# Turning node states by VectorE blocks and a DRAM bounce in place of the DMA transpose, with a skewed order of layers

### What does this kernel compute?

```python
h = jnp.maximum(_layernorm(x, axis=-1), 0.0)        # x: (64, 128, 128)
A = (adj != 0).astype(x.dtype)                      # adj: (64, 128, 128) int32
for i in range(3):
    m = jnp.einsum('bnd,de->bne', h, weight[i])
    aggr = jnp.einsum('bst,bsd->btd', A, m)
    gi = aggr @ w_ih.T + b_ih;  gh = h @ w_hh.T + b_hh
    i_r, i_z, i_n = split(gi);  h_r, h_z, h_n = split(gh)
    r = sigmoid(i_r + h_r);  z = sigmoid(i_z + h_z)
    n = tanh(i_n + r * h_n)
    h = (1.0 - z) * n + z * h
return x + h
```

### What does the change do?

The DMA transposes go. A turn of a state is now made of a VectorE transpose of 32x32 blocks in both fp16 planes at once, four DMAs that write it to DRAM, and four that read it back in the order of the blocks; for the normalised input one read suffices, and TensorE reads the planes in a strided order. The first five groups' inputs and eight states at the beginning and the end are turned by TensorE in fp16, and VectorE copies them out of PSUM. The order of the items is skewed: layer 1 of a group, layer 2 of the group two before, layer 3 of the group four before. Layer 3 isn't turned: x comes in a second time with the features on the partitions, VectorE adds it, and the result is stored so. The host lays out x, adj, the weights and the output, so that each partition's part of a load is one row; some weight turns in the preparation go with that.

```diff
...
+ORDER = ([(1, 0), (1, 1), (1, 2), (1, 3), (2, 0), (2, 1), (1, 4), (2, 2), (3, 0), (1, 5), (2, 3), (3, 1)]
+         + [i for g in range(6, GROUPS) for i in ((1, g), (2, g - 2), (3, g - 4))]
+         + [(2, GROUPS - 2), (2, GROUPS - 1)] + [(3, g) for g in range(GROUPS - 4, GROUPS)])
...
+TURNED_FIRST = range(5)
+BOUNCED_FIRST = [g for g in range(GROUPS) if g not in TURNED_FIRST]
+BOUNCED_STATES = [(1, g) for g in range(3, GROUPS - 1)] + [(2, g) for g in range(2, GROUPS - 2)]
+TURNED_STATES = [i for i in ORDER if i[0] < LAYERS and i not in BOUNCED_STATES]
...
+FLIP = {(0, g): 6 if g == 5 else AT[1, g] - 4 for g in BOUNCED_FIRST} | {i: AT[i] + 3 for i in BOUNCED_STATES}
+BOUNCES = sorted(FLIP, key=lambda what: (FLIP[what], -what[0]))
...
+        bounce = nc.dram_tensor("bounce", [len(BOUNCES), P, 2 * N], F16, kind="Internal").ap()
...
+        def part0(g, c):
+            return parts[:, 0, g % SLOTS, :].rearrange("p (j c g s) -> p c g j s", j=GPG, c=2, g=GPG)[:, c]
+        def columns0(t):
+            return t.rearrange("p (g j s) -> p g j s", g=GPG, j=GPG)
+        def turned16(c, b):
+            return ps_turn[:, :].bitcast(F16)[:, c * N + b * P:c * N + (b + 1) * P]
...
-            def flip(dst, src, done):
-                sp.dma_start_transpose(dst.rearrange("p (b n) -> p b n", n=P), src).then_inc(done, 16)
...
-            def parts0(group, j):
-                sp.wait_ge(s_nodes0, group + 1)
-                for c in (0, 1):
-                    flip(state16[:, 0, j, c, :], nodes16[:, 0, j, c, :], s_parts0[c][j])
-            def nodes(it):
-                sp.wait_ge(s_hi[it.layer - 1], it.group + 1)
-                flip(nodes16[:, 1, it.j, 0, :], state16[:, 1, it.j, 0, :], s_nodes[0][it.j])
-                sp.wait_ge(s_lo[it.layer - 1], it.group + 1)
-                flip(nodes16[:, 1, it.j, 1, :], state16[:, 1, it.j, 1, :], s_nodes[1][it.j])
...
+            def write_flipped(what):
+                k = BOUNCE_NO[what]
+                sp.wait_ge(s_flip, k + 1)
+                for j in range(GPG):
+                    sp.dma_start(bounce[k].rearrange("(i d) (j x) -> j d i x", i=GPG, j=GPG)[j],
+                                 flipped[j * Q:(j + 1) * Q, k % SLOTS, :].rearrange("d (i x) -> d i x", i=GPG)
+                                 ).then_inc(s_landed[k % SLOTS], 16)
+            def read_back(what):
+                k = BOUNCE_NO[what]
+                layer, g = what
+                sp.wait_ge(s_landed[k % SLOTS], (k // SLOTS + 1) * GPG * 16)
+                if layer == 0:
+                    wait_before(sp, s_kept, done(1, g - SLOTS))
+                    sp.dma_start(parts[:, 0, g % SLOTS, :], bounce[k]).then_inc(landed(what)[0], 16)
+                    return
+                wait_before(sp, s_agg, done(layer + 1, g - SLOTS))
+                dst = nodes[:, layer, g % SLOTS, :].rearrange("p (a j d) -> p j a d", j=GPG, d=Q)
+                for j in range(GPG):
+                    sp.dma_start(dst[:, j], bounce[k].rearrange("p (j a d) -> j p a d", j=GPG, d=Q)[j]
+                                 ).then_inc(landed(what)[0], 16)
...
+            def store(g):
+                sp.wait_ge(s_state, done(LAYERS, g))
+                sp.dma_start(out[:, g, :], result[:, g % SLOTS, :]).then_inc(s_store[g % SLOTS], 16)
...
-            def hidden_part_r(it, first_use):
-                hi, lo = (state16[:, source(it), it.j, c, :] for c in (0, 1))
-                if it.layer == 1:
-                    for c in (0, 1):
-                        pe.wait_ge(s_parts0[c][it.j], (it.batch + 1) * 16)
+            def hidden_part(it, gate, bank):
+                layer, g = it
+                if layer == 1:
+                    hi, lo, cols = part0(g, 0), part0(g, 1), columns0(bank[:, :])
                 else:
-                    pe.wait_ge(s_lo[it.layer - 2], it.group + 1)
-                wait_before(pe, s_r, it.n - 1)
-                product(ps_r[it.parity], R, WHH, hi, lo, True, False, first_use)
-            def hidden_part_z(it, first_use):
-                hi, lo = (state16[:, source(it), it.j, c, :] for c in (0, 1))
-                wait_before(pe, s_z, it.n - 1)
-                product(ps_z[it.parity], Z, WHH, hi, lo, True, False, first_use)
-            def hidden_part_n(it, first_use):
-                hi, lo = (state16[:, source(it), it.j, c, :] for c in (0, 1))
-                wait_before(pe, s_state, it.n - 1)
-                product(ps_n[it.parity], NN, WHH, hi, lo, True, True, first_use)
+                    hi, lo, cols = part(layer - 1, g, 0), part(layer - 1, g, 1), bank[:, :]
+                product(cols, gate, WHH, hi, lo, True, gate == NN, AT[it] == 0)
...
             def turn(it):
-                pe.wait_ge(s_state, it.n + 1)
-                wait_before(pe, s_taken, it.group)
-                for b in range(GPG):
-                    cols = slice(b * P, (b + 1) * P)
-                    m = pe.transpose(ps_turn[:, cols], state[:, 1, it.j, cols], ident[:, :])
+                layer, g = it
+                pe.wait_ge(s_lo, splits(it))
+                wait_turn_free(pe, it)
+                for c in (0, 1):
+                    for b in range(GPG):
+                        m = pe.transpose(turned16(c, b), part(layer, g, c)[:, b * P:(b + 1) * P], ident16[:, :])
                 m.then_inc(s_turn, 1)
...
-            def turn_first(j):
-                pe.wait_ge(s_normed, (j + 1) * GPG)
-                if j > 0:
-                    pe.wait_ge(s_parts0[1][j - 1], 16)
-                for b in range(GPG):
-                    cols = slice(b * P, (b + 1) * P)
-                    m = pe.transpose(ps_turn[:, cols], normed[:, j, cols], ident[:, :])
+            def turn_first(g):
+                wait_turn_free(pe, (0, g))
+                if g == 0:
+                    pe.wait_ge(s_normed, GPG)
+                    for b in range(GPG):
+                        cols = slice(b * P, (b + 1) * P)
+                        m = pe.transpose(ps_turn[:, cols], normed[:, 0, cols], ident[:, :])
+                else:
+                    pe.wait_ge(s_nodes0, g + 1)
+                    for c in (0, 1):
+                        for b in range(GPG):
+                            m = pe.transpose(turned16(c, b), node_graph(0, g, c, b), ident16[:, :])
                 m.then_inc(s_turn0, 1)
...
+            def parts0(g):
+                dve.wait_ge(s_turn0, g + 1)
+                wait_before(dve, s_kept, done(1, g - SLOTS))
+                dve.tensor_copy(parts[:, 0, g % SLOTS, :].rearrange("p (j a s) -> p a j s", j=GPG, s=Q),
+                                ps_turn[:, :].bitcast(F16).rearrange("p (a j s) -> p a j s", j=GPG, s=Q)
+                                ).then_inc(s_parts0, 1)
...
             def new_state(it):
...
+                else:
+                    dve.wait_ge(s_with_x, g + 1)
+                    wait_before(dve, s_store[g % SLOTS], g // SLOTS * 16)
+                    dve.scalar_tensor_tensor(out=result[:, g % SLOTS, :], in0=kept[:, n % 2, :], scalar=1.0 / H_SCALE,
+                                             in1=ps_n[n % 2][:, :], op0=ALU.mult, op1=ALU.add).then_inc(s_state, 1)
...
+            def with_x(it):
+                _, g = it
+                bank = ps_n[AT[it] % 2]
+                dve.wait_ge(s_fresh, AT[it] + 1)
+                dve.wait_ge(s_xt[g % SLOTS], (g // SLOTS + 1) * 16)
+                dve.tensor_tensor(bank[:, :], x_turned[:, g % SLOTS, :], bank[:, :], ALU.subtract).then_inc(s_with_x, 1)
...
+            def turned_nodes(it):
+                layer, g = it
+                dve.wait_ge(s_turn, turns(it))
+                wait_before(dve, s_agg, done(layer + 1, g - SLOTS))
+                dve.tensor_copy(nodes[:, layer, g % SLOTS, :], ps_turn[:, :].bitcast(F16)).then_inc(s_nodes, 1)
+            def flip(what):
+                layer, g = what
+                k = BOUNCE_NO[what]
+                if layer == 0:
+                    dve.wait_ge(s_nodes0, g + 1)
+                    src = nodes[:, 0, g % SLOTS, :]
+                else:
+                    dve.wait_ge(s_lo, splits(what))
+                    src = parts[:, layer, g % SLOTS, :]
+                wait_before(dve, s_landed[k % SLOTS], k // SLOTS * GPG * 16)
+                dve.transpose(flipped[:, k % SLOTS, :].rearrange("p (i a s) -> p i a s", i=GPG, s=Q),
+                              src.rearrange("p (a i d) -> p i a d", i=GPG, d=Q)).then_inc(s_flip, 1)
...
+            def step(m, back):
+                it, b1, b2, b3 = back
                 if b2 is not None:
+                    if b2[0] == LAYERS:
+                        with_x(b2)
                     new_state(b2)
                 if b1 is not None:
                     reset_part(b1)
                 if it is not None:
                     u_lo(it)
-                if b3 is not None and b3.layer == LAYERS:
-                    result(b3)
-                if prepare:
-                    if st.m in STATS_AT:
```

(254 more changed lines are left out.)

581 lines of the change are left out of this document (286 added, 295 removed).

### What did one profiled run look like?

One profiled execution on the slowest core, in us unless ns is written; L12 is line 12 of the kernel. 1 busy time (PEld: TensorE's weight loads), 2 busy tenths in 40 slices (PEclk: granted clock), 3 DMA queues, 4 the chain that ended last, 5 costly groups with the idle time before them and its releaser, 6 DMA issues.

```text
span 248.4 us, 4703 instructions
## 1 busy us (share of the span) xinstructions
PE 232.6 (94%) x1370; PEld 121.2 (49%) x1370; DVE 178.7 (72%) x380; ACT 183.0 (74%) x316; POOL 160.7 (65%) x185
## 2 busy tenths in 40 slices
PE   7759889999999999999999999999999999999971
PEld 4334345454455554545555545454555554545530
DVE  0985758698877578798866777889677565665754
ACT  3274897888888587988888669899887686867640
POOL 4344787759875758588976586688867656464320
PEclk9986999999999999999999999999999999999997
DMA  7990013464665425545536342335236242423113
GB/s 195 291 282 4 4 37 67 98 141 118 138 127 127 114 59 130 120 125 128 131 107 148 84 95 53 63 63 105 43 75 135 65 106 46 81 45 63 24 55 114
DMA packets 74156, 24.87 MB, mean 100 GB/s; under 512 B 48746, under 2 KB 74096, under 8 KB 74144
## 3 DMA queue, kind: packets, MB, share of 16 engines
q1 hardware_dynamic: 73616, 24.33, 42.8%
q0 software_dynamic: 128, 0.20, 0.3%
q10 hardware_dynamic: 400, 0.20, 0.3%
HBM read 8.98 MB, written 4.19 MB: 53 GB/s over the span
## 4 chain that ended last, share of the span: by engine, by line
PE 86%; DVE 7%; ACT 3%; POOL 1%; issue 1%; DVEq 0%; ACTq 0%; POOLq 0%
PE ps_r L297 8%; PE ps_z L298 8%; PE ps_r L301 8%; PE ps_z L297 8%; PE ps_z L301 8%; PE ps_r L298 8%; PE ps_u L349 4%; PE ps_n L387 4%; PE ps_u L350 4%; PE ps_n L389 4%; PE ps_n L388 4%; PE ps_n L297 4%; PE ps_n L301 4%; PE ps_n L298 4%; PE ps_turn L397 3%; PE ps_turn L306 1%
## 5 line engine op out<-in xcount | busy, mean ns | idle before, releaser
L732 POOL TENSOR_TENSOR kept<-z_sb,state 128x512 f32<-128x512 f32 x48 | 61.0, 1271 | 50.6 <-ACT z_sb L473 44.9
L636 DVE SCALAR_TENSOR_TENSOR ps_n<-z_sb,ps_n 128x512 f32<-128x512 f32 x48 | 33.4, 695 | 48.3 <-ACT ps_n L486 48.1
L486 ACT ACTIVATE ps_n<-ps_n,biases,back_scale 128x512 f32<-128x512 f32 x48 | 36.0, 750 | 38.8 <-PE ps_n L389 38.8
L479 ACT ACTIVATE r_sb<-ps_r,gate_bias,back_scale 128x512 f32<-128x512 f32 x48 | 37.1, 772 | 4.7 <-PE ps_r L301 4.7
L473 ACT ACTIVATE z_sb<-ps_z,gate_bias,back_scale 128x512 f32<-128x512 f32 x48 | 37.1, 773 | 0.0
L737 POOL TENSOR_TENSOR state<-state 128x512 f16<-128x512 f32 x32 | 37.0, 1156 | 0.0
L629 DVE SCALAR_TENSOR_TENSOR ps_n<-ps_n,bhn_scaled,r_sb 128x512 f32<-128x512 f32 x48 | 35.9, 749 | 0.0
L622 DVE SCALAR_TENSOR_TENSOR u<-ps_u,u 128x512 f16<-128x512 f32 x48 | 32.8, 684 | 2.9 <-ACT u L491 1.4
L644 DVE SCALAR_TENSOR_TENSOR state<-ps_n,kept 128x512 f32<-128x512 f32 x48 | 33.2, 691 | 1.6
L457 ACT ACTIVATE normed<-x_all,shift,inv_std 128x128 f32 (+1 forms) x64 | 27.3, 493 | 4.4 <-POOL shift L719 4.4
L349 PE MATMUL ps_u<-adj_one,nodes 128*128 (+1 forms) x192 | 27.1, 222 | 2.6 <-POOL nodes L723 2.0
(11 more groups left out here) (103 smaller groups left out, 484.1 us busy)
## 6 DMA issues: line engine op xcount, KB each, us to landing
x_all<-in_x SPq DMA_DIRECT2D x16, 256.0 KB, 3.9
adj_int<-in_adj SPq DMA_DIRECT2D x16, 256.0 KB, 4.2
out_h<-x_all SPq DMA_DIRECT2D x16, 256.0 KB, 2.3
nodes<-state SPq DMA_TRANSPOSE x64, 2.4
state<-nodes SPq DMA_TRANSPOSE x24, 2.5
wih_rows<-in_L_gnn_w_ih ACTq DMA_DIRECT2D x1, 192.0 KB, 3.8
wl_rows<-in_L_gnn_weight SPq DMA_DIRECT2D x1, 192.0 KB, 3.4
whh_rows<-in_L_gnn_w_hh POOLq DMA_DIRECT2D x1, 192.0 KB, 5.3
```

Source lines behind the costliest of these rows:

```text
L479: act.activation(r_sb[:, :], ps_r[it.parity][:, :], ACT.Sigmoid, bias=gate_bias[:, R:R + 1], scale=back_scale[:, R:R + 1]).then_inc(s_r, 1)
L486: act.activation(bank[:, :], bank[:, :], ACT.Tanh, bias=biases[:, NN:NN + 1], scale=back_scale[:, NN:NN + 1]).then_inc(s_tanh, 1)
L636: dve.scalar_tensor_tensor(out=ps_n[it.parity][:, :], in0=z_sb[:, it.parity, :], scalar=1.0, in1=ps_n[it.parity][:, :], op0=ALU.subtract, ...
L732: pool.tensor_tensor(kept[:, it.parity, :], z_sb[:, it.parity, :], state[:, source(it), it.j, :], ALU.mult).then_inc(s_kept, 1)
```

### How long did it take before?

| what | value |
|---|---|
| time, median of 3 | 250.64 us |
| profiled execution, its span | 250.35 us, 248.4 us |
| TensorE busy | 232.6 us (94%), mean granted clock 0.979 |
| VectorE, ScalarE, GpSimd busy | 178.7, 183.0, 160.7 us |
| share of the chain that ended last | PE 86%, DVE 7%, ACT 3% |
| VectorE per group: adjacency, 4 statistics, 4 moments | 0.99, 4 x 0.277, 4 x 0.151 us |
| DMA issue to landing: load of x, store, a transpose | 3.9, 2.3, 2.4 us |

### What was expected?

TensorE bounds the kernel before from 26 to 239 us; VectorE was to become the limit. 250.6 + 4 (rounds) - 1 (TensorE outside them) - 3 (start) - 1 (end) = 249.6; predicted 249.5 us, range 241 to 262.

### What happened to the run time?

Slower: a run takes 18.4% more time than it did.

The changed kernel took 296.76 us, the median of 4 runs (295.24 to 297.29), beside 250.63 for the kernel before: the ratio is 1.184, with a 95% interval of 1.178 to 1.190. It is slower by 46 us, far outside the range that was given.

The account below looks back on a forecast made before the run.

Parts of the forecast that it names:

- Small pieces: DMA queues: 24 bounced states read back in 4096 pieces of 64 B, 23 ns a packet, could make it 268 us.
- VectorE full: Ten rounds of three steps: VectorE becomes the limit at 13.6 to 13.9 us a round, losing 4 us in all.
- The 13.0 us that the forecast gave TensorE alone: Rounds of three steps: TensorE alone needs 13.0 us, where a round with its turn takes 13.4 before.
- Earlier start and shorter end: First aggregation begins about 3 us before 18.05; at the end the last turn and its addition go, 1 us saved.

Follow-up runs that it names:

- a quarter of each turn: The changed kernel with one write and one read a turn, VectorE transposing only 256 of 1024 columns from the fifth block turn on: 254.63 us, ratio 1.020.

### Why was the prediction wrong?

The forecast was 249.5 us, no change, in a range of 241 to 262; the kernel took 296.76 us.

**The main cause: SyncE's queue, which the forecast left out of its sum.** The forecast added up the work of TensorE and VectorE and priced the DMA engines, but put the issuing of the DMAs at nothing. A block turn of a state needs four DMAs to DRAM and four back. SyncE takes 0.44 us to issue a write and 0.58 us or more a read, and it stands still for 1.6 us between them on average (37.7 us in 23 waits), because the reads are next in its order and must not start until the writes have landed. A step of the other engines takes 4.33 us. The ten rounds of three steps took 172.3 us where they took 133.9 before (items 12 to 42, each counted from the start of its VectorE operation that multiplies by (z - 1)), and between 105 and 200 us the chain that ended last holds nothing but SyncE's issues and the landings that it waits for.

With the read alone moved one step later the kernel took 278.0 us; with the four writes alone made one, 277.1 us; with both, and every piece of 64 B of the reads kept, 262.0 us. So 35 of the 46 us go when nothing but SyncE's order and the writes is eased. With one write and one read a turn, both in rows of 2 KB, and all work of the other engines kept, it took 257.1 us, which is 39.7 us less.

Up to 104.7 us TensorE does not wait once for a read back, since a turn is begun four steps ahead of its use and SyncE uses up that lead first: the write of a block turn that VectorE began at 65.4 us was issued 3.0 us later, of one begun at 79.6 us 8.0 us later, and of one begun at 103.5 us 13.1 us later.

**Small pieces: named as the way to be slow, with the wrong mechanism.** The forecast priced 4096 packets of 64 B a turn at 23 ns, the mean packet time before, as a load of the DMA engines, and got 268 us as the worst. Both parts missed. With the reads in pieces of 512 B the kernel sent 86,016 packets fewer, and its queue's share of the 16 DMA engines' time went from 57.3% of 295.5 us to 47.7% of 269.0 us: (0.573 x 295.5 - 0.477 x 269.0) x 16 = 656 us of engine time, or 7.6 ns a packet. And with one write and the later read, all the small packets were sent and the rounds were as fast as with one write and one read (both kernels reached item 39 at 212.6 to 212.7 us). Their price is paid mainly in SyncE's order: four small-piece reads took it 2.4 to 5.0 us to issue, four of 512 B mostly 1.8 us. Pieces of 512 B alone brought the kernel to 270.8 us. The Trainium skill, DMA: Bandwidth & Descriptors, section Issuing engines are not separate DMA queues, calls the time on the sequencer that starts a DMA "usually small relative to the DMA itself". One issue of 0.44 us is small beside a landing of 2.1 us; four in a row take 1.9 us and are not, and for a queue that has eight of them a turn the measurement decides.

**VectorE full: right in mechanism and nearly in size, but hidden behind SyncE.** The forecast put a block turn at 1.1 us and a round of three steps at 13.6 to 13.9 us, and the loss in ten rounds at 4 us. A turn takes 1.16 us to the next start (1.23 us in its row), adding x 0.83 us where 0.6 were forecast, and statistics and adjacency 1.6 us where 1.9 to 2.2 were. With one write and one read a turn a round took 13.4 to 13.9 us, with VectorE waiting almost nowhere, and the ten rounds 3.6 us more than before. With a quarter of each turn they took 0.6 us more than before, 13.45 us a round. The 13.0 us that the forecast gave TensorE alone were not reached even then: in a step behind a layer-3 item TensorE starts the product of gate n 0.60 us after the matmul before it, in place of 0.22, because VectorE must first add x and release the PSUM bank, and such a step took 4.76 us, as long as one with the turn of a result took before.

**Earlier start and shorter end: right, but the start is lost again.** The first aggregation began at 14.26 us in place of 18.05, 3.8 us earlier where 3 were forecast, and the end after the last item is 1.4 us shorter where 1 was forecast. The forecast took it that the steps between would keep their pace. From item 0 to item 12 they took 64.2 us in place of 56.4, and 63.3 even with one write and one read. In that kernel's trace TensorE waits in this stretch 4.2 us, in three waits, for GpSimd's low halves of the first groups, which from the second group on it now must have before it can turn them (before, it turned the normalised values), and 3.6 us for VectorE. Before, all its waits in the stretch came to 2.7 us. No run tested this, and the remaining 2 us of the stretch were not taken apart.

**The last items** were not in the sum. The items after the 42nd took 24.5 us with one write and one read in place of 21.6 before: most steps there add x between the (z - 1) operation and the release of the PSUM bank, and steps of 4.75 to 5.2 us are seen. In the changed kernel they took 27.5 us: its order leaves the last turns the fewest steps, and four reads take longer to issue and to land than one.

### What carries over to other kernels?

Count what the queue that issues the DMAs has to do in a step, as for any other engine: the number of its issues times what one takes in the trace, plus every wait that stands in its order ahead of work that others need. A trip through DRAM is two transfers with a wait between them; put that wait a step later, or other DMAs into it. A lead of some steps hides an overfull queue only until it is used up, so look at the pace of the late rounds, not of the first ones. Whether issuing the reads from another engine would do as well was not run.

### What did the runs show of the hardware?

- An issue from SyncE took 0.32 us for a write or read of 2 KB rows, 0.44 us for one of 512 B pieces, and 0.58 us for one with 1024 pieces of 64 B (medians); with the read a step later, four such reads took up to 5.0 us.
- A DMA of 64 KB to DRAM in pieces of 512 B landed 2.1 us after its issue. One of 256 KB in rows of 2 KB landed after 2.8 to 3.0 us when the reads moved small pieces, and after 2.0 us, or 2.7 us with a quarter of each turn, when those were wide too.
- Small packets took the DMA engines little: 86,016 more of them for the same bytes added 7.6 ns each, an estimate from the queue's shares of two kernels.
- A VectorE block turn of 128x1024 fp16 took 1.23 us, 1.16 from start to start, and one of 128x256 0.43 us; a copy of 128x1024 fp16 from PSUM took 0.66 to 0.69 us.
- Behind a wait of TensorE of 2.3 us its granted clock stayed at 1.00 for 1 us and was then 0.50 for 3.4 us, in which TensorE was busy throughout, before it came back to 1.00.
